# A one-number memset on GpSimd behind each scatter of edge rows

**Profile.** The page is one execution under the profiler, slowest core; times in us unless marked ns, Lnnn a source line. Parts: engine busy times, 40 slices in busy tenths (PEclk is TensorE's granted clock), DMA queues, the critical chain, the costliest instruction groups (busy, mean ns, idle before and its releaser), DMA issues.

```text
span 744.3 us, 14420 instructions
## 1 busy us (share of the span) xinstructions
PE 555.5 (75%) x3649; PEld 414.2 (56%) x3649; DVE 565.7 (76%) x2576; ACT 481.2 (65%) x1155; POOL 612.5 (82%) x651
## 2 busy tenths in 40 slices
PE   3999999999999999999999999999998200000000
PEld 2778887887888888888555565555566200000000
DVE  8999999999999999999899999999999200000000
ACT  5898899999999999998677777777776000000000
POOL 4888888888888888888388888888888888888883
PEclk9999999999999999999999999999999555555555
DMA  8799998999999998995466766666676444444432
GB/s 316 258 331 332 343 341 330 350 332 344 338 333 335 346 336 334 349 336 202 130 115 117 127 118 114 114 114 117 116 127 111 51 35 36 35 35 35 35 35 18
DMA packets 79306, 147.39 MB, mean 198 GB/s; under 512 B 9623, under 2 KB 60492, under 8 KB 66990
## 3 DMA queue, kind: packets, MB, share of 16 engines
q1 hardware_dynamic: 44574, 121.26, 46.3%
q0 software_dynamic: 34704, 25.85, 24.9%
HBM read 69.67 MB, written 77.40 MB: 198 GB/s over the span
## 4 chain that ended last, share of the span: by engine, by line
PE 47%; DVE 19%; POOL 18%; issue 10%; DMA 2%; ACT 1%; DVEq 1%; SPq 0%; POOLq 0%
PE ps L462 22%; POOL out_dram L398 18%; PE ps L447 14%; DVE eqs L941 8%; PE ps L453 7%; DVE stat L924 3%; PE ps L543 1%; DVE stat L835 1%; DVE xs L967 1%; PE ps L475 1%; PE ps L527 1%; DMA xs<-x_dram 1%; DMA out_dram<-xdst,sidx 1%; ACT hne L682 1%; DVE chain L798 1%
## 5 line engine op out<-in xcount | busy, mean ns | idle before, releaser
L398 POOL DMA_INDIRECT out_dram<-xdst,sidx x196 | 304.7, 1555 | 70.1 <-issue 54.9
L625 ACT ACTIVATE hn<-xs,chain 128x128 f32<-128x128 f32 x539 | 232.1, 487 | 2.3 <-DVE chain L822 2.3
L363 POOL DMA_INDIRECT xdst<-x_dram,dst_i x196 | 192.0, 979 | 33.1 <-issue 33.1
L462 PE MATMUL ps<-lw_sb,hT 128*128 128x128 f32 x1568 | 212.4, 279 | 0.0
L462 PEld LDWEIGHTS ps<-lw_sb,hT 128*128 128x128 f32 x1568 | 191.1, 192 | 4.2 <-issue 1.2
L835 DVE BATCH_NORM_STATS2 stat<-xs 128x6 f32<-128x128 f32 x776 | 176.9, 274 | 0.0
L830 DVE TENSOR_TENSOR xs<-ps,xs 128x512 f32<-128x512 f32 x196 | 134.1, 684 | 7.5 <-PE ps L453 2.1
L447 PE MATMUL ps<-ident,hn 128*128 128x128 f32 x784 | 126.7, 285 | 12.9 <-ACT hn L625 12.4
L357 POOL TENSOR_SCALAR hn<-xs,chain 128x128 f32<-128x128 f32 x245 | 110.4, 454 | 16.5 <-DVE chain L822 9.0
L447 PEld LDWEIGHTS ps<-ident,hn 128*128 128x128 f32 x784 | 85.3, 142 | 62.9 <-issue 51.8
L941 DVE SCALAR_TENSOR_TENSOR eqs<-ps,srcg,before 128x384 bf16<-128x384 f32 x196 | 117.0, 608 | 0.2 <-issue 0.2
(11 more groups left out here) (106 smaller groups left out, 514.9 us busy)
## 6 DMA issues: line engine op xcount, KB each, us to landing
xs<-x_dram SPq DMA_DIRECT2D x48, 1024.0 KB, 7.3
out_dram<-xs SPq DMA_DIRECT2D x48, 1024.0 KB, 5.2
y_dram<-xdst SPq DMA_DIRECT2D x49, 256.0 KB, 2.6
xs<-attr_t_dram SPq DMA_DIRECT2D x49, 100.0 KB
xdst<-x_dram,dst_i POOLq DMA_INDIRECT x196
out_dram<-xdst,sidx POOLq DMA_INDIRECT x196, 3.3
xs<-x_dram SPq DMA_DIRECT2D x2, 512.0 KB, 4.3
out_dram<-xs SPq DMA_DIRECT2D x4, 256.0 KB
```

Of the source, the lines that this page charges most:

```text
L363: nc.gpsimd.indirect_dma_start(xdst[:, t, :], None, x, bass.IndirectOffsetOnAxis(ap=dst_i[:, t:t + 1], axis=0)).then_inc(gathered_early if ...
L398: nc.gpsimd.indirect_dma_start(out, bass.IndirectOffsetOnAxis(ap=sidx[:, t:t + 1], axis=0), xdst[:, t, :], None, compute_op=ALU.add).then_ ...
L462: last = nc.tensor.matmul(ps[:, QUADS + q, k * P:(k + 1) * P], hT[:, q, k * P:(k + 1) * P], lw_sb[:, :], start=(q % 2 == 0 and k == 0), st ...
L625: last = nc.scalar.activation(hn[:, q, k, :], xs[:, s, t, :], ACT.Identity, bias=chain[:, s, 7, t:t + 1], scale=chain[:, s, 6, t:t + 1])
```

**Timings so far.**

- median of 3 runs: 745.98 us (745.18 to 747.73)
- profiled execution, its own time: 746.06 us
- its span in the trace: 744.3 us
- GpSimd (POOL) busy: 612.5 us, 82%
- VectorE (DVE) busy: 565.7 us, 76%
- TensorE (PE) busy: 555.5 us, 75%
- POOL busy, 470 to 600 us: 108.66 of 130 us
- POOL busy, 600 to 744 us: 112.17 of 144 us
- DVE busy, 600 to 744 us: 2.02 of 144 us

**Task.**

```python
h = jnp.maximum(_layernorm(x, axis=-1), 0.0)
W = jax.nn.relu(edge_attr @ mlp_w1 + mlp_b1) @ mlp_w2 + mlp_b2
messages = W * h[dst]
agg = jax.ops.segment_sum(messages, src, num_segments=h.shape[0])
x = x + (h + agg) @ lin_w + lin_b
```

**Change tried.** Behind each scatter, GpSimd writes 0.0 to one number of a new scratch row of one partition and 196 numbers, a different number for each scatter. Nothing reads the row.

```diff
         clash = sb("clash", [P, RING, QUAD])
+        idle = sb("idle", [1, ET])
...
                 nc.gpsimd.indirect_dma_start(
                     out, bass.IndirectOffsetOnAxis(ap=sidx[:, t:t + 1], axis=0),
                     xdst[:, t, :], None, compute_op=ALU.add).then_inc(scattered[k], 16)
+                nc.gpsimd.memset(idle[:, t:t + 1], 0.0)
```

**Forecast.** GpSimd's 196 scatters were taken to bound the kernel from about 367 us on; a gap 0.025 us shorter, 196 times, saves 5 us, giving 741 us, between 728 and 758 (faster 0.48, within 0.3% 0.22, slower 0.30).

**After the run.** About level: a run takes 0.30% more time than it did.

The kernel with the memsets takes 748.28 us (median of 8 runs, 747.53 to 749.12) against 745.99 us (8 runs, 745.18 to 747.73). The ratio is 1.0030 with a 95% interval of 1.0019 to 1.0041: slower by 0.3%, which is little, but the whole interval lies above 1. The profiled execution took 748.53 us, its span is 746.8 us.

What follows compares the result with a forecast made beforehand.

Steps and rivals of the forecast that it cites:

- GpSimd alone sets the time: From about 367 us to the end: 196 scatters, period 1.86 us, about 364 us; any change to one period counts 196 times.
- the scatter's own 1.555 us: Busy time of each of the 196 scatters on GpSimd, to which the prediction added only the gap.
- the split of the gap: Between scatters: 0.04 plus 0.16 to 0.17 us around the memset, 0.10 less than 0.30; new gap likeliest 0.28 us.
- The memset's own cost: In the gap between two scatters: 0.03 to 0.10 us for writing a single number, likeliest 0.075.
- The strongest way to the slower side: The 0.30 us start only after the memset: 0.10 us added 196 times, about 20 us, 766 us; slower in all 0.30.
- the long end of the predicted gap: Between scatters, with the memset at 0.10 us: a new gap of 0.31 us in the range 0.24 to 0.31.

**Why the prediction was wrong.**

**What held.** The prediction said that from about 367 us on GpSimd alone sets the time: it issues 196 scatters one behind the other, and what happens to one period, from the start of a scatter to the start of the next, reaches the end 196 times. So it was. The stretch of the first 192 scatters grew by 2.76 us, the other engines' work in it is unchanged to 0.01 us, and the kernel became 2.3 us slower (748.28 against 745.99 us).

**The main cause of the measured outcome.** A scatter that comes after a memset takes about 13 ns longer: 1567 ns on average against 1555. The prediction had no term for this: it reckoned with the gap between scatters alone and kept the scatter's own 1.555 us as it was. Times 192 that is 2.5 us of the 2.76 us by which the stretch grew; the other 0.3 us is one wait for the landing of an earlier scatter. With the memset behind only every other scatter, the scatters right after a memset took 1.57 us and those between 1.55, and the kernel lost 1.23 us, half as much. A second memset behind each scatter added nothing (748.55 us beside 746.63 for the kernel before, scatters of 1568 ns). A bare semaphore increment in the memset's place cost nothing (746.39 beside 746.63 us, scatters of 1555 ns), and a number in partition 64 in place of 0 cost the same as the change (748.84 beside 746.63 us, 1567 ns). With memsets of 128x64 and 128x128 numbers the scatters took 1567 and 1568 ns as well. So this cost does not come from one more instruction in the queue, depends neither on which of these two partitions is written nor on how many numbers are, and is paid once for each scatter that has memsets ahead of it.

**The step that failed: the split of the gap.** A scatter starts 0.30 us after the one before it ended. The prediction took these 0.30 us apart by analogy with the node stage (the first 365 us, in which GpSimd also gathers rows with indirect DMAs and has ordinary instructions between them): 0.04 us from a DMA to the next instruction and 0.16 to 0.17 us from an instruction to the next DMA. That left 0.10 us for the memset, of which it hoped to save 0.025 us per scatter, 5 us in all. But behind a memset the 0.30 us are a floor, counted from the end of the scatter, and not a sum of which a part falls away. With one number the memset ended 0.03 us behind the scatter and the next scatter started 0.27 us later; with two memsets the last ended another 0.03 us later and the next scatter started 0.24 us after it. In both the scatters lay 0.30 us apart, as without a memset. The 0.17 us of the node stage showed only where a memset ended late: with 128x64 numbers it ended 0.165 us behind the scatter and the gap was 0.335 us, with 128x128 it ended 0.22 us behind it and the gap was 0.39 us. The next scatter starts at whichever is later, 0.305 us after the scatter's end or 0.17 us after the memset's end. Both numbers stood in the trace of before, but no row there showed an indirect DMA starting less than 0.30 us after another; the prediction took that for granted.

**The memset's own cost.** It was put at 0.03 to 0.10 us in the gap. In the gap it cost nothing: its record starts 0.98 us into the scatter and sticks out by 0.03 us, within the idle 0.30. The strongest way to the slower side, the memset's 0.10 us added whole for 766 us, did not happen either.

**What was luck.** The measured 748.28 us lies inside the predicted range of 728 to 758, and the long end of the predicted gap, 0.31 us in place of 0.30, would also have added some 2 us. The gap did not do that; the time came from the scatter's own record.

**What stays open.** What GpSimd does in these 13 ns is not shown, and apart from the semaphore increment nothing but memsets was tried between the scatters. The trace of before has a relative of it, which the prediction passed over. At the end of the node stage three gathers follow each other, the first behind an ordinary instruction (timeline of POOL, 336 to 356 us):

```profile
350.10 1.10 POOL L357 TENSOR_SCALAR hn<-xs,chain 128x128 f32<-128x128 f32 x2
351.36 0.98 POOL L363 DMA_INDIRECT xdst<-x_dram,dst_i  x1 [0.16 <-issue]
352.64 0.96 POOL L363 DMA_INDIRECT xdst<-x_dram,dst_i  x1 [0.30 <-issue]
353.91 0.95 POOL L363 DMA_INDIRECT xdst<-x_dram,dst_i  x1 [0.31 <-issue]
```

The gather behind the ordinary instruction takes 0.98 us, as the gathers do on average (979 ns), and the two behind a gather 0.96 and 0.95. Ahead of the last four scatters there are two gathers more, which fetch the list of repeated rows: the one that follows a scatter takes 1.02 us, the other 0.98, and the scatter behind them 1.62, before and after the change. A change from one kind of work to another seems to cost the indirect DMA that comes next some tens of nanoseconds. But these are few cases, the gathers differ in what they fetch, and before the change the scatters behind the list's gathers fell back step by step (1.62, 1.58, 1.57, 1.56 us), while one scatter behind a memset is enough; no run took that apart.

**What to carry to other kernels.**

An idle gap between two instructions of a chain can be a floor and not a sum: that two neighbours of another kind stand closer says nothing about what a third one between them saves, as long as no row shows the shorter distance for the pair in question. A memset on GpSimd behind a scatter costs only these 13 ns here as long as it ends no later than some 0.13 us after the scatter (0.305 less 0.17, by the two bounds), and beyond that it also widens each gap. An effect of 13 ns per scatter is found in the mean of the group, 1555 against 1567, and in the start-to-start distance, not in the busy total of the instruction that was added.

**What the hardware showed that was not expected.**

- The record of a one-number memset behind a scatter lasts 625 ns, and its sum of 122.4 us stands on the page of the engine that sets the time; the start-to-start distance of the scatters says that it costs 14 ns on average. The one memset in the runs that started only after its scatter had ended has a record of 0.09 us. The Trainium skill says of this, in "Perfetto Trace Analysis", section "GPSIMD Engine Instruction": "time them by the start-to-start spacing of consecutive instructions". The trace agrees: 1.873 against 1.859 us.
- A memset of 128x64 with a semaphore increment ended 0.165 us behind the scatter and one of 128x128 0.22, while the one of a single number, without the increment, ended 0.035 us behind it. From 64 to 128 columns the gap grows by 0.056 us, 0.9 ns a column; by that slope the end at one column would be some 0.11 us. The difference of some 0.07 us goes with the number of partitions, with the increment or with the wait that these two runs have besides; they were not taken apart.
